# Cross-attention and quantised FFN over 16 batches: q's low part, a bias sum and the first scores take other places in the step

**Profiler page.** The page is one execution under the profiler, slowest core; times in us unless marked ns, Lnnn a source line. Parts: engine busy times, 40 slices in busy tenths (PEclk is TensorE's granted clock), DMA queues, the critical chain, the costliest instruction groups (busy, mean ns, idle before and its releaser), DMA issues.

```text
span 462.1 us, 7679 instructions
## 1 busy us (share of the span) xinstructions
PE 359.9 (78%) x2353; PEld 290.3 (63%) x2383; DVE 294.8 (64%) x813; ACT 210.2 (45%) x389; POOL 196.1 (42%) x285
## 2 busy tenths in 40 slices
PE   0074774757999989898989898989898989958631
PEld 0033543446877778787878787878787878756520
DVE  0494553658587958595858585767676666855532
ACT  0024541413546655555554554545554555552402
POOL 8301050204446362635353645453645453462632
PEclk9997778878999988897979897979897979997965
DMA  7903034141255252624261625261616151550001
GB/s 269 325 6 105 1 93 105 34 105 60 66 132 138 73 148 72 154 90 134 75 157 58 169 82 143 72 159 62 177 54 164 56 140 59 128 139 22 23 23 45
DMA packets 45669, 47.54 MB, mean 103 GB/s; under 512 B 9785, under 2 KB 36669, under 8 KB 45629
## 3 DMA queue, kind: packets, MB, share of 16 engines
q1 hardware_dynamic: 44096, 45.64, 34.4%
q10 hardware_dynamic: 1532, 1.42, 1.0%
HBM read 33.93 MB, written 13.11 MB: 102 GB/s over the span
## 4 chain that ended last, share of the span: by engine, by line
PE 36%; issue 14%; POOL 14%; ACT 5%; DMA 3%; DVE 2%; SPq 1%; POOLq 0%; ACTq 0%; DVEq 0%
PE bank L1066 14%; PE bank L1170 8%; PE bank L1266 4%; PE bank L1139 4%; POOL y_dca L482 4%; PE bank L1277 2%; POOL wo_raw L430 2%; POOL q_lo L439 2%; POOL wo_raw L496 2%; POOL f_small L426 2%; ACT q_hi L526 2%; ACT prob_store L611 1%; POOL wo_raw L489 1%; DMA q_stack<-stack_scratch 1%; PE bank L1189 1%
## 5 line engine op out<-in xcount | busy, mean ns | idle before, releaser
L1170 PE MATMUL bank<-v_aug,prob_store 128*128 128x66 f32 x512 | 79.6, 307 | 23.2 <-ACT prob_store L611 16.5
L1170 PEld LDWEIGHTS bank<-v_aug,prob_store 128*128 128x128 f32 x512 | 74.8, 221 | 27.1 <-ACT prob_store L611 18.3
L439 POOL TENSOR_TENSOR k_lo<-wkv_raw,k_hi 128x448 f16<-128x448 f32 x16 | 19.4, 1210 | 135.9 <-issue 121.6
L611 ACT ACTIVATE prob_store<-bank,exp_scale 128x512 f32<-128x512 f32 x64 | 42.0, 681 | 31.1 <-PE bank L1151 31.1
L890 DVE TENSOR_REDUCE neg_max<-bank 128x4 f32<-128x448 f32 (+1 forms) x128 | 45.1, 414 | 13.1 <-PE bank L1139 13.1
L454 POOL TENSOR_TENSOR finals<-seg_out 128x128 f32<-128x128 f32 x64 | 31.1, 486 | 49.3 <-DVE seg_out L903 46.8
L622 ACT ACTIVATE wkv_raw<-bank,affine 128x448 f32<-128x448 f32 (+1 forms) x32 | 22.4, 748 | 43.8 <-PE bank L1204 43.6
L1015 DVE TENSOR_REDUCE f_small<-wo_raw 128x1 f32<-128x512 f32 x16 | 11.0, 686 | 48.8 <-POOL wo_raw L430 48.8
L1066 PE MATMUL bank<-wq_hi,xT_hi 128*128 128x512 f32 x64 | 31.1, 487 | 6.6 <-issue 6.6
L1150 PE MATMUL bank<-q_stack,k_stack 128*128 128x128 f16 x256 | 34.1, 220 | 2.0 <-ACT maxT L526 2.0
L1151 PE MATMUL bank<-maxT,sel 128*128 128x128 bf16 x256 | 33.9, 219 | 0.0
(11 more groups left out here) (195 smaller groups left out, 931.7 us busy)
## 6 DMA issues: line engine op xcount, KB each, us to landing
k_stack<-stack_scratch SPq DMA_DIRECT2D x64, 128.0 KB, 2.7
q_stack<-stack_scratch SPq DMA_DIRECT2D x64, 128.0 KB, 3.2
x_in<-in_x SPq DMA_DIRECT2D x16, 256.0 KB, 2.9
out<-finals SPq DMA_DIRECT2D x16, 256.0 KB, 2.8
y_in<-in_ctx SPq DMA_DIRECT2D x16, 128.0 KB, 2.6
y_dcaT<-in_x SPq DMA_DIRECT2D x8, 256.0 KB, 3.2
stack_scratch<-k_hi SPq DMA_DIRECT2D x16, 128.0 KB, 1.7
stack_scratch<-k_lo SPq DMA_DIRECT2D x16, 128.0 KB, 1.7
```

What stands on the lines that cost most here:

```text
L439: g.tensor_tensor(lo[:, :, 0:keys], blocks(n)[:, :, 0:keys], hi[:, :, 0:keys], ALU.subtract).then_inc(done.sem, 1)
L611: s.activation(flat(probs[:, gr % 2]), bank[4 + gr % 2][:, :], ACT.Exp, scale=exp_scale[:, 0:1]).then_inc(probs_ready.sem, 1)
L1170: last = mm(bank[6 + gr % 2][:, VW * h:VW * (h + 1)], probs[:, gr % 2, h], v_aug[:, Bt.parity, HG * gr + h], start=True, stop=True)
```

**Starting point.**

- median of two runs: 459.94 us
- profiled execution, its own time: 463.86 us
- its span: 462.1 us
- TensorE busy (matmul): 359.9 us, 78%
- VectorE busy: 294.8 us, 64%
- ScalarE busy: 210.2 us, 45%
- GpSimd busy: 196.1 us, 42%
- mean granted TensorE clock: 0.871

**Computes.**

```python
def _ln(t, w, b): ...                      # per head, HD = 32
def _attn(q, k, v): ...                    # softmax(q k^T * HD**-0.5) v
xn = layernorm(x)
q = _ln((xn @ Wq + bq) by 16 heads); k = _ln(y_main @ Wk + bk); v = y_main @ Wv + bv
k_dca, v_dca = y_dca @ Wkv_dca + bkv_dca   # k_dca also through _ln
ctx = _attn(q, k, v) + _attn(q, k_dca, v_dca)
x = x + ctx @ Wo + bo
xq, kq, bq = fake_quant of layernorm(x), kernel, bias   # 8 bits, by row or column
x = x + fake_quant(relu(xq @ kq + bq))
```

**Change tried.**

- q's low part moves from GpSimd to VectorE, ahead of the maximum over the centred FFN row.
- On GpSimd the sum of x and the output bias moves behind the centring and both FFN roundings.
- q and k are written by VectorE with the head innermost in each group of four (`head_inner`), so that in the scratch a channel's four heads lie together: the stack is loaded in rows of 4 KB, k in two transfers of 64 partitions and not in four of 32; q's high part goes before the low part is there.
- The first two groups' scores move from the end of the step to the beginning of the next, behind the value product and ahead of the y and x transposes; their maxima on VectorE move behind the context's low part.

```diff
-        norm_rows = sb("norm_rows", [1, 6, HG, HD])
+        norm_rows = sb("norm_rows", [1, 6, HD, HG])
...
-            def spread(N, stack, which, parts, landed):
-                for slot, part in enumerate(parts):
-                    sp.dma_start(stack[HD * slot:HD * (slot + 1), N.parity].rearrange("p g c n -> p g (c n)"),
-                                 stack_scratch[N.parity, which, part].rearrange("(g d) n -> d g n", d=HD)
-                                 ).then_inc(landed.sem(N), 16)
+            def rows(t):
+                return t.rearrange("p g c n -> p (g c n)")
...
+                    pair = put.rearrange("w s (d g) n -> w (s d) (g n)", g=HG)
+                    k_to, q_to = rows(k_stack[:, N.parity]), rows(q_stack[:, N.parity])
...
-                    spread(N, k_stack, 0, (0, 1, 0, 1), kstack_in)
-                    sp.wait_ge(*q_put.of(N))
-                    spread(N, q_stack, 1, (0, 0, 1, 1), qstack_in)
+                    for copy in range(2):
+                        sp.dma_start(k_to[2 * HD * copy:2 * HD * (copy + 1)], pair[0]).then_inc(kstack_in.sem(N), 16)
+                    for part in range(2):
+                        sp.wait_ge(*(qhi_put, qlo_put)[part].of(N))
+                        for slot in (2 * part, 2 * part + 1):
+                            sp.dma_start(q_to[HD * slot:HD * (slot + 1)], pair[1, HD * part:HD * (part + 1)]
+                                         ).then_inc(qstack_in.sem(N), 16)
...
                     low(k_lo, k_n, k_hi, kn_ready, khi_ready, k_put, klo_ready, MAIN)
-                    low(q_lo, q_n, q_hi, qn_ready, qhi_ready, q_put, qlo_ready, P)
...
-                    g.tensor_tensor(x_plus, x_res[Bt.parity], out_bias[:], ALU.add).then_inc(xplus_ready.sem, 1)
                 centred()
                 if D is not None:
...
                     g.tensor_scalar(f_yr, f_y, f_small[:, 13:14], ROUND, ALU.mult, ALU.add
                                     ).then_inc(yrnd_ready.sem, 1)
                 if C is not None:
...
                     g.tensor_scalar(f_rnd, f_cent, f_small[:, 8:9], ROUND, ALU.mult, ALU.add
                                     ).then_inc(frnd_ready.sem, 1)
+                if Bt is not None:
...
+                    g.tensor_tensor(x_plus, x_res[Bt.parity], out_bias[:], ALU.add).then_inc(xplus_ready.sem, 1)
...
+            def by_head(ap):
+                return ap.rearrange("p (c g d) -> p c g d", g=HG, d=HD)
+            def head_inner(ap):
+                return ap.rearrange("p (c d g) -> p c g d", g=HG, d=HD)
...
                 if C is not None:
                     low_part(cT_lo, cT_hi, bank[6][:, :], chi_ready, attn_ready, C, clo_ready)
+                if Bt is not None:
+                    maxima(0)
+                    maxima(1)
                 if N is not None:
...
-                    v.tensor_tensor(grouped(q_t), grouped(q_raw[:, N.parity]), wide(qk_small[:, 5, 0]), ALU.mult
+                    v.tensor_tensor(head_inner(q_t), by_head(q_raw[:, N.parity]), wide(qk_small[:, 5, 0]), ALU.mult
...
                     v.reciprocal(f_small[:, 13:14], row_scale(D)).then_inc(yscale_steps.sem, 1)
+                if N is not None:
+                    dve.wait_ge(*qn_ready.of(N))
+                    dve.wait_ge(*qhi_ready.of(N))
+                    if N.has(1):
+                        dve.wait_ge(*qlo_put.of(N.back(1)))
+                    v.tensor_tensor(flat(q_lo[:]), q_n, flat(q_hi[:]), ALU.subtract).then_inc(qlo_ready.sem, 1)
...
                     sum_squares(0, P, q_sq, qsq_ready, qss_ready)
-                if N is not None:
-                    maxima(0)
-                    maxima(1)
...
                 if Bt is not None:
                     if Bt.first():
                         pe.wait_ge(sel_made.sem, 4)
+                    pe.wait_ge(*kstack_in.of(Bt))
+                    pe.wait_ge(*qstack_in.of(Bt))
+                    scores(0)
+                    scores(1)
...
-                if N is not None:
-                    pe.wait_ge(*kstack_in.of(N))
-                    pe.wait_ge(*qstack_in.of(N))
-                    scores(0)
-                    scores(1)
                 if Bt is not None:
                     pe.wait_ge(*ctx_ready.of(Bt))
```

More of the change, by code:

```diff
@@ L215, in xattn_ffn @@
         vdca_loaded = parity_signal("vdca_loaded")
-        kstack_in, qstack_in = parity_signal("kstack_in", 64), parity_signal("qstack_in", 64)
+        kstack_in, qstack_in = parity_signal("kstack_in", 32), parity_signal("qstack_in", 64)
         ln1_steps = signal("ln1_steps", 4)
@@ L234, in xattn_ffn @@
         dcacols_ready = signal("dcacols_ready", 2)
-        q_put, k_put = signal("q_put", 2, 16), signal("k_put", 2, 16)
+        qhi_put, qlo_put, k_put = signal("qhi_put", 1, 16), signal("qlo_put", 1, 16), signal("k_put", 2, 16)
         scores_ready = signal("scores_ready", G)
@@ L346, in step @@
                     sp.wait_ge(*qhi_ready.of(N))
-                    sp.dma_start(put[1, 0], flat(q_hi[:])).then_inc(q_put.sem, 16)
+                    sp.dma_start(put[1, 0], flat(q_hi[:])).then_inc(qhi_put.sem, 16)
                     sp.wait_ge(*qlo_ready.of(N))
-                    sp.dma_start(put[1, 1], flat(q_lo[:])).then_inc(q_put.sem, 16)
+                    sp.dma_start(put[1, 1], flat(q_lo[:])).then_inc(qlo_put.sem, 16)
                     if N.has(2):
@@ L413, in setup_rows @@
                 pool.wait_ge(norms_in.sem, 16 * 6)
-                g.tensor_copy(norm_rows[:], norm_w[0:1].unsqueeze(2).to_broadcast([1, 6, HG, HD])
+                g.tensor_copy(norm_rows[:], norm_w[0:1].unsqueeze(3).to_broadcast([1, 6, HD, HG])
                               ).then_inc(rows_made.sem, 1)
@@ L497, in step @@
                                     ).then_inc(frnd_ready.sem, 1)
+                if Bt is not None:
+                    if Bt.first():
+                        pool.wait_ge(out_bias_ready.sem, 1)
+                    pool.wait_ge(*xres_loaded.of(Bt))
+                    if Bt.has(1):
+                        pool.wait_ge(*x1_ready.of(Bt.back(1)))
+                    g.tensor_tensor(x_plus, x_res[Bt.parity], out_bias[:], ALU.add).then_inc(xplus_ready.sem, 1)
                 if Bt is not None:
@@ L656, in step @@
                 if N is not None:
-                    high(q_hi, q_n, qn_ready, P, q_put, qhi_ready)
+                    high(q_hi, q_n, qn_ready, P, qhi_put, qhi_ready)
                     if N.first():
@@ L730, in grouped @@
                 return ap.rearrange("p (h d) -> p h d", d=HD)
+            def by_head(ap):
+                return ap.rearrange("p (c g d) -> p c g d", g=HG, d=HD)
+            def head_inner(ap):
+                return ap.rearrange("p (c d g) -> p c g d", g=HG, d=HD)
             def wide(ap):
-                return ap.unsqueeze(2).to_broadcast([ap.shape[0], ap.shape[1], HD])
+                return ap.rearrange("p (c g) -> p c g", g=HG).unsqueeze(3).to_broadcast([ap.shape[0], XC, HG, HD])
             def centre(heads, chunks, means, done):
@@ L817, in setup_dca @@
                 for j in range(2):
-                    v.tensor_tensor(grouped(dca_t[:, j]), grouped(kv_dca[:, j, 0]), wide(dca_small[:, 5, j]), ALU.mult
+                    v.tensor_tensor(head_inner(dca_t[:, j]), by_head(kv_dca[:, j, 0]), wide(dca_small[:, 5, j]), ALU.mult
                                     ).then_inc(dcat_ready.sem, 1)
@@ L883, in maxima @@
                 def maxima(gr):
[L884 to L887, removed]
+                    dve.wait_ge(*scores_ready.of(Bt, gr + 1))
+                    if Bt.has(1):
+                        dve.wait_ge(*maxlo_ready.of(Bt.back(1)))
                     s4 = bank[4 + gr % 2][:, :].rearrange("p (h n) -> p h n", n=P)
@@ L944, in step @@
                         dve.wait_ge(*kT_ready.of(N.back(1)))
-                    v.tensor_tensor(grouped(k_t[0:MAIN]), grouped(k_raw[0:MAIN, N.parity]),
+                    v.tensor_tensor(head_inner(k_t[0:MAIN]), by_head(k_raw[0:MAIN, N.parity]),
                                     wide(qk_small[0:MAIN, 5, 1]), ALU.mult).then_inc(kt_ready.sem, 1)
@@ L1097, in setup_columns @@
                 for n in range(6):
-                    last = mm(bank[6][:, n:n + 1], norm_rows[0:1, n].rearrange("a g d -> a (g d)"), ident[0:1, 0:1],
+                    last = mm(bank[6][:, n:n + 1], norm_rows[0:1, n].rearrange("a d g -> a (d g)"), ident[0:1, 0:1],
                               start=True, stop=True)
@@ L1131, in scores @@
                 def scores(gr):
-                    b = N if gr < 2 else Bt
                     if gr >= 2:
-                        pe.wait_ge(*max_ready.of(b, 2 * (gr - 1)))
-                    elif b.has(1):
-                        pe.wait_ge(*probs_ready.of(b.back(1), gr + 3))
+                        pe.wait_ge(*max_ready.of(Bt, 2 * (gr - 1)))
+                    elif Bt.has(1):
+                        pe.wait_ge(*probs_ready.of(Bt.back(1), gr + 3))
```

(4 more changed lines are left out.)

**Effect.** Run time went down by 3.3%.

The changed kernel takes 444.48 us (median of 11 runs, 442.56 to 447.88) against 459.94 us; the ratio is 0.9673, with a 95% interval of 0.9639 to 0.9707. That is 15.5 us less, where 26 were forecast. The profiled execution took 444.01 us, its span is 442.2 us, the mean granted TensorE clock 0.928 (before 0.871). That of the kernel before took 463.86 us, 3.9 us above its median, so the two spans lie 19.9 us apart and the medians 15.5 us.

What follows compares the result with a forecast made beforehand. Bound by a chain from GpSimd over VectorE to TensorE once per step, not one full engine. 1.68 us less some 0.4, perhaps a little more: about 1.5 us in some 17 steps, 26 us, giving 434 us; 8 in 10 between 414 and 450.

Steps and rivals of the forecast that it cites:

- q's low part and the sum of x and bias, 2.46 us on GpSimd: GpSimd ahead of the centring: taking both off brings centring, quantising scale and normalise about 2.4 us earlier.
- 1.5 us in each of some 17 steps: Net gain per step: 1.68 us less some 0.4, perhaps a little more; 26 us in all.
- 1.68 us of idle less a little: TensorE ahead of the third weighing: it can win back its 1.68 us of idle, less some 0.4.
- perhaps a little more: TensorE: a small unsized extra gain from running without the pause, counted into the about 1.5 us a step.
- the strided store of q and k: VectorE's writes of q and k with the head innermost: should cost nothing.
- the longer rows shorten the transfers: Stack loads: larger rows shorten transfers that nothing in the chain waits for; no gain counted.
- the moved first scores: VectorE, between context's low part and head LayerNorm: 1.42 us of maxima delay k, q and second maxima by 0.3 to 0.8.
- The feared outcome: VectorE becomes the limit if moved maxima make its later operations 1.7 us or more late: gain eaten, 460 to 465 us.

**Why the prediction was right in direction and too large in size.**

The main cause of the measured gain is TensorE's clock. Before, TensorE stood idle for 1.35 to 1.68 us ahead of the third weighing of the values (the third of four products of probabilities and values) in each of ten steps, and after the pause its granted clock fell to 0.50, for 6.8 us in seven of them and 3.4 us in three; such a step took 22.73 us in the mean, against 20.1 and 19.8 us in the two steps ahead of them, at 1.00. The three with the shorter low clock took 22.0 to 22.2 us, the seven 22.7 to 23.3. With the pause filled by matmuls that nobody reads, and no other edit, the kernel took 438.71 instead of 459.73 us: 21.0 us by the clock, with GpSimd's and VectorE's work ahead of the third weighing as long as before (8.19 us against 8.24). The change gets the clock back by ending the pause: through its ten steps the clock is 1.00, and they take 20.76 us, against 20.25 with the pause filled. (The Trainium skill, "TensorE: Matmul & The Clock Gate", section "HAM oscillation — how this bites in real kernels", describes a kernel that waits in every iteration and starts each one at the low clock. This trace agrees in the pattern, with a pause and then 0.50 in each of the ten steps; the page's example waits longer, and for a DMA.)

Point by point:

- The forecast was 434 us, with 414 to 450 as its range, and the 444.48 us lie inside. That q's low part and the sum of x and bias, 2.46 us on GpSimd, lengthened the chain and made TensorE idle was right. These two moves alone, without the new layout and the moved scores, brought the kernel to 432.52 us, 27.2 us under the kernel before and 12.0 us under the whole change.
- The sum was 1.5 us in each of some 17 steps. Both factors were mis-sized, in opposite directions, and that they cancelled in part is luck. The pause and the low clock that the change ended are in ten steps only, those in which every stage has a batch; the profiles have 22.73 to 20.76 us there, 1.97 us each, and that is all of the difference between the two spans (19.7 of 19.9 us). And the 1.97 us is not 1.68 us of idle less a little: the clock alone is worth 2.5 us a step (22.73 to 20.25 with the pause filled), and it stood in the prediction as "perhaps a little more". The rest of the change gave some of that back.
- That the strided store of q and k should cost nothing was the step that failed. VectorE's two writes, with 16 bytes between successive elements, took 1.07 and 1.09 us instead of 0.69 each, and VectorE had become the limit (31% of the chain, from 2%). With the layout alone put back the kernel took 437.11 us, 7.4 us less. That the longer rows shorten the transfers did not show either: a load of q's stack, of the same 128 KB, took 4.0 us from issue to landing in rows of 4 KB, and 3.2 us before and with the layout put back. In neither of these two kernels with the moved scores is a wait of TensorE put down to a stack load, so the layout had no wait to shorten; before, the loads of q's stack were 1% of the chain. (The Trainium skill, "SBUF — State Buffer", section "Door 1: The DMA port swizzle", says that each access that crosses to a new 16-byte line pays a penalty. The 0.38 and 0.41 us agree with that; the same note's four fp32 elements as the stride that is free, if read as a step of four elements, does not agree with them.)
- For the moved first scores 0.3 to 0.8 us a step were expected. Between the kernel with the two GpSimd moves alone and the one with the moved scores besides, the step grows from 19.68 to 20.46 us, 0.78 us, and the median time by 4.6 us: the top of the expected range by the step, less by the medians. (The second kernel also sends q's high part ahead of the low part; the two were not run apart.) At the end of the step, the maxima ran while VectorE had to wait for the transposed context; behind it, they leave a hole of 1.16 us and then add their 1.4.
- Not foreseen: the sum of x and bias now runs beside VectorE's last combination of the result, which takes 1.85 us instead of 0.74 in the ten steps. With the sum cut to 16 columns the combination took 0.80 us and the kernel 438.82 us, 5.7 us less. This comes with the sum's new place: it is also there, at 1.85 us in ten steps, in the kernel with the two GpSimd moves alone, so the 27.2 us of those moves are already net of it. (The Trainium skill, "SBUF — State Buffer", section "SBUF: two separate sides", has VectorE operations with two SBUF inputs and GpSimd operations lock each other out of a shared port pair for a whole instruction. The 1.1 us are near the 1.28 us that the sum takes; by the records the combination starts 0.03 us ahead of the sum and is yet the one that waits, which the page's rule, first come first served, doesn't say.)

The feared outcome, VectorE as the new limit and the time at 460 to 465 us, came true in kind and not in size: the moved maxima, the strided writes and the held combination all lie on VectorE. Of the 27.2 us that the two GpSimd moves gave, the moved scores took back 4.6 us and the layout 7.4 us.

Open: where some 3.5 of the 7.4 us of the layout lie (the profiles show 3.9 us, of them 0.30 us in each of ten steps), what the two GpSimd moves are worth one by one, and how much they gave by a shorter chain beside the clock.

**What to carry to other kernels.**

Price a pause of TensorE by the step after it: compare the same stretch at both granted clocks (here the pause was 1.35 to 1.68 us, and filling it, with no other work moved, gave 2.5 us a step), and try a few filler matmuls before rearranging other engines. When work is moved onto an engine or behind a wait, list that engine's operations in the new order with what runs on its neighbour at that time, since an operation that was hidden in a wait is free only there. The layout with longer rows was paid for by the engine that writes it (1.09 us a write instead of 0.69); check first that something waits for the transfer.

**What the runs showed of the hardware.**

- An idle of 1.35 to 1.68 us on TensorE, behind some 20 us of almost unbroken work, was followed by half the clock, for 6.8 us in seven steps and 3.4 us in three. Idle bits of 0.2 to 0.6 us in the changed kernel were not, nor were 0.8 to 1.0 us in each of ten steps of the kernel with the two GpSimd moves alone.
- Filler matmuls are cheap: with 7 of 512 columns added in each of ten steps of the kernel before, TensorE's busy time fell from 359.9 to 353.0 us, since all else ran at the full clock for longer.
- A VectorE operation on three full tiles was held for 1.1 us by a GpSimd sum that took its usual 1.28 us; in this pair the loss was on VectorE alone. It is not always so: in the changed kernel, beside q's low part on VectorE, GpSimd's rounding of the FFN's output took 1.12 us, against 0.70 before (no run takes that pair apart).
- An fp32 write of 512 columns with 16 bytes between elements took 1.09 us against 0.69 us.
